# Attention and FFN layer on eight cores: V ahead of Q and K in the front, loads in contiguous pieces, V's bias added on Pool

**Profiler page.** One profiled execution on the slowest core, in us unless ns is written; L12 is line 12 of the kernel. 1 busy time (PEld: TensorE's weight loads), 2 busy tenths in 40 slices (PEclk: granted clock), 3 DMA queues, 4 the chain that ended last, 5 costly groups with the idle time before them and its releaser, 6 DMA issues.

```text
span 312.1 us, 4266 instructions; the slowest of 8 cores (307.6 to 312.1 us)
## 1 busy us (share of the span) xinstructions
PE 283.9 (91%) x1308; PEld 121.6 (39%) x1334; DVE 184.8 (59%) x308; ACT 123.8 (40%) x199; POOL 125.5 (40%) x90
## 2 busy tenths in 40 slices
PE   7543699999999999999999999999999999999980
PEld 3110244444444333334444444444444444444430
DVE  0222107521232787887797797787787787776572
ACT  2100622302230222344654654555555555552363
POOL 1000000093000124278845845844944944946340
PEclk9955599999997899999999999999999999999997
DMA  5999998079990135445357559557557555441333
GB/s 120 300 312 336 330 313 271 3 100 147 254 343 7 32 62 57 79 78 103 101 103 202 168 102 205 159 111 204 163 106 204 166 103 138 121 82 68 101 101 137
DMA packets 63846, 47.51 MB, mean 152 GB/s; under 512 B 51770, under 2 KB 52922, under 8 KB 63824
## 3 DMA queue, kind: packets, MB, share of 16 engines
q1 hardware_dynamic: 60928, 40.64, 49.4%
q0 software_dynamic: 2896, 6.60, 9.4%
HBM read 28.67 MB, written 8.39 MB: 119 GB/s over the span
## 4 chain that ended last, share of the span: by engine, by line
PE 82%; DMA 7%; SPq 4%; DVE 2%; issue 2%; ACT 1%; ACTq 0%; DVEq 0%
PE PB L382 36%; PE PB L281 18%; PE PB L395 15%; DMA BCOL<-bcols 6%; PE PB L358 5%; PE PB L361 2%; PE PB L272 2%; PE PB L274 2%; SPq L170 1%; PE PB L373 1%; SPq L165 1%; DMA x1t<-x1b 1%; SPq L167 1%; DVE M L482 1%; PE PB L316 1%
## 5 line engine op out<-in xcount | busy, mean ns | idle before, releaser
L382 PE MATMUL PB<-VH,pt 128*128 128x512 bf16 x500 | 112.8, 379 | 0.7 <-issue 0.2
L382 PEld LDWEIGHTS PB<-VH,pt 128*128 128x128 bf16 x512 | 48.8, 98 | 60.7 <-issue 4.0
L281 PE MATMUL PB<-WV,XT 128*128 128x512 bf16 x250 | 62.3, 404 | 9.8 <-ACT KT L619 7.0
L395 PE MATMUL PB<-WEFF,x1t 128*128 128x512 bf16 x251 | 57.3, 379 | 1.4 <-DMA x1t<-x1b 1.2
L738 POOL TENSOR_SCALAR ring<-ring,R,NM 128x1024 f32<-128x1024 f32 x16 | 19.2, 1198 | 70.0 <-ACT x1b L647 70.0
L476 DVE TENSOR_TENSOR VH<-PB,BVB 128x512 bf16<-128x512 f32 x32 | 21.4, 688 | 40.0 <-PE PB L281 39.0
L626 ACT ACTIVATE p<-PB,NM 128x2048 bf16<-128x2048 f32 x16 | 31.5, 1967 | 30.3 <-DVE NM L484 30.2
L281 PEld LDWEIGHTS PB<-WV,XT 128*128 128x128 bf16 x256 | 25.4, 102 | 45.0 <-issue 19.9
L741 POOL TENSOR_TENSOR ring<-ring,BB 128x1024 f32<-128x1024 f32 x16 | 37.7, 2356 | 2.4
L733 POOL TENSOR_TENSOR ring<-ring,VT 128x1024 f32<-128x1024 f32 x16 | 37.6, 2351 | 2.4
L482 DVE TENSOR_REDUCE M<-PB 128x1 f32<-128x2048 f32 x16 | 36.6, 2290 | 2.1 <-PE PB L361 2.1
(11 more groups left out here) (70 smaller groups left out, 193.3 us busy)
## 6 DMA issues: line engine op xcount, KB each, us to landing
out<-ring SPq DMA_DIRECT2D x15, 512.0 KB, 2.9
stg<-xT SPq DMA_DIRECT2D x6, 1024.0 KB, 17.0
stg<-wvT SPq DMA_DIRECT2D x4, 1024.0 KB, 18.2
ring<-x POOLq DMA_DIRECT2D x8, 512.0 KB, 21.2
ring<-x SPq DMA_DIRECT2D x8, 512.0 KB, 4.5
stga<-xT SPq DMA_DIRECT2D x4, 512.0 KB, 10.6
WEFF<-WT POOLq DMA_DIRECT2D x8, 256.0 KB, 10.9
WQS<-wqkT SPq DMA_DIRECT2D x4, 288.0 KB, 9.4
```

Source lines behind the costliest of these rows:

```text
L281: return te.matmul(bank(VBANK[u]), XT[:, c * S + t * 128:c * S + (t + 1) * 128], WV[:, c * D + n * 512:c * D + (n + 1) * 512], start=(c == ...
L382: ins = te.matmul(bank(4 + n), PT[i % 4][:, c * 128:(c + 1) * 128], VH[:, c * D + n * 512:c * D + (n + 1) * 512], start=(c == 0), stop=(c ...
L395: ins = te.matmul(bank(6 + n), X1T[i % 4][:, c * 128:(c + 1) * 128], WEFF[:, c * D + n * 512:c * D + (n + 1) * 512], start=(c == 0), stop= ...
```

**Timings so far.**

- time, median of 3 runs: 313.92 us
- span of the profiled execution, slowest core: 312.1 us (other cores from 307.6)
- TensorE matmuls busy: 283.9 us, 91%
- VectorE busy: 184.8 us, 59%
- ScalarE busy: 123.8 us, 40%
- Pool busy: 125.5 us, 40%
- mean granted TensorE clock, slowest core: 0.946 of full speed
- HBM read, written: 28.67 MB, 8.39 MB

**Computes.**

```python
q = x @ w_q.T + b_q                      # 2048 x 129
k = x @ w_k.T + b_k                      # 2048 x 129
v = x @ w_v.T + b_v                      # 2048 x 1024
attn = softmax(q @ concat(k_0, k).T)     # 2048 x 2049
x = layernorm(x + (x + attn @ concat(v_0, v)))
lilora = up_aux @ (lora_up @ (lora_down @ down_aux))
h = x @ W.T + b + x @ lilora.T
x = layernorm(x + (x + h))
```

**Patch.** x and the V weights are laid out on the host in pieces of 128 partitions x 1024 floats, one piece for two chunks of the inner dimension and 512 columns, so that each partition of a piece is contiguous in memory. The weights of Q and K are two contiguous halves and come after the V weights. V is computed first: the eight row tiles of the first 1024 rows with the first column half, then with the second, then Q and K blocks and the rest of V. The warming matmuls go from 30 to 18, and 4 more stand after each of three early steps. The evacuation of V is a plain copy; V's bias is added by Pool, half of it to each x tile and with the extra value corrected for it.

```diff
-NWARM = 30
+NWARM = 18
+NFILL = 4
-VU = [(t, n) for t in range(NT) for n in range(2)]
-VBANK = [2, 3, 4, 5, 6, 7, 0, 1] + [4 + u % 4 for u in range(16)] + [4 + u % 2 for u in range(8)]
+VU = ([(t, 0) for t in range(8)] + [(t, 1) for t in range(8)]
+      + [(t, n) for t in range(8, NT) for n in range(2)])
+VBANK = [u % 8 for u in range(16)] + [4 + u % 4 for u in range(8)] + [4 + u % 2 for u in range(8)]
...
 # SyncE
-            for p in range(4):
-                sy.dma_start(WQS[:, 2 * p * WQ:(2 * p + 2) * WQ].rearrange("p (c w) -> p c w", c=2),
-                             wqkT_v[:, 2 * p:2 * p + 2, :]).then_inc(q_wqk[p], 16)
-                sy.dma_start(STG0[p][:, :].rearrange("p (c w) -> p c w", c=2),
-                             xT_v[:, 2 * p:2 * p + 2, 0:512]).then_inc(q_x0[p], 16)
-            for p in range(4):
-                sy.dma_start(STG[2 + p][:, :].rearrange("p (c w) -> p c w", c=2),
-                             wvT_v[:, 2 * p:2 * p + 2, :]).then_inc(q_wv[p], 16)
+            def load_x(k, slot):
+                sy.dma_start(STG[slot][:, :], xP_d[k, :, :]).then_inc(q_xp[k], 16)
+            def load_wv(k, slot):
+                sy.dma_start(STG[slot][:, :], wvP_d[k, :, :]).then_inc(q_wv[k], 16)
+            for p in range(4):
+                load_x(p, p)
+                load_wv(p, 4 + p)
+            for p in range(4):
+                load_x(4 + p, 8 + p)
+            for p in range(4):
+                sy.wait_ge(a_xp, p + 1)
+                load_wv(4 + p, p)
+            for h in range(2):
+                sy.dma_start(WQS[:, 4 * h * WQ:4 * (h + 1) * WQ],
+                             wqkP_d[h, :, :]).then_inc(q_wqk[h], 16)
             sy.dma_start(BCOL[:, :], bcols_d[:, :]).then_inc(q_bcol, 16)
+            for p in range(4):
+                sy.wait_ge(v_wv, p + 1)
+                load_x(8 + p, 4 + p)
+            for p in range(4):
+                sy.wait_ge(v_xp, p + 1)
+                load_x(12 + p, 8 + p)
...
 # TensorE
+            def vblocks(us, p):
+                if p < 3:
+                    for c in (2 * p, 2 * p + 1):
+                        for u in us:
+                            vmm(u, c)
+                else:
+                    for u in us:
+                        vmm(u, 6)
+                        vmm(u, 7).then_inc(t_v, 1)
             def vfirst():
+                for p in range(4):
+                    te.wait_ge(a_xp, p + 1)
+                    te.wait_ge(v_wv, p + 1)
+                    vblocks(range(0, 4), p)
+                    if p < 3:
+                        warm(NFILL)
+                for p in range(4):
+                    te.wait_ge(v_xp, p + 1)
+                    vblocks(range(4, 8), p)
+                for p in range(4):
+                    te.wait_ge(a_wv, p + 1)
+                    if p == 0:
...
                     else:
+                        vblocks(range(8, 16), p)
...
             warm(NWARM)
-            qk0()
             vfirst()
+            qk(0)
             qk(1)
-            for u in range(8, 16):
-                vunit(u)
+            te.wait_ge(a_xp, 8)
+            vunit(16)
             qk(2)
-            for u in range(16, 18):
-                vunit(u)
+            vunit(17)
             qk(3)
             vunit(18)
...
 # VectorE
             def vevac(u):
-                ve.tensor_tensor(VH[:, t * D + n * 512:t * D + (n + 1) * 512],
-                                 bank(VBANK[u]), BVB[:, n * 512:(n + 1) * 512],
-                                 OP.add).then_inc(v_v, 1)
+                ve.tensor_copy(VH[:, t * D + n * 512:t * D + (n + 1) * 512],
+                               bank(VBANK[u])).then_inc(v_v, 1)
...
 # Pool
+            def add_bv(i):
+                g.wait_ge(q_x[i], 16)
+                g.tensor_tensor(RING[i % NS][:, :], RING[i % NS][:, :], BVB[:, :],
+                                OP.add).then_inc(g_xb, 1)
             def add_sink(i):
+                add_bv(i)
                 g.wait_ge(v_rl, i + 1)
-                g.wait_ge(q_x[i], 16)
...
+            g.tensor_tensor(V0B[:, :], V0B[:, :], BVB[:, :], OP.subtract).then_inc(g_dv, 1)
+            g.wait_ge(g_dv, 1)
+            g.tensor_scalar(BVB[:, :], BVB[:, :], 0.5, None, OP.mult).then_inc(g_dv, 1)
+            g.wait_ge(g_dv, 2)
...
 # host
+def pieces(a, blocks):
+    v = a.reshape(blocks, 512, 4, 2, 128).transpose(0, 2, 4, 3, 1)
+    return np.ascontiguousarray(v.reshape(blocks * 4, 128, 1024))
```

More of the change, by code:

```diff
@@ L34, in build_nc @@
     x_d = nc.dram_tensor("x", [S, D], F32, kind="ExternalInput")
-    xT_d = nc.dram_tensor("xT", [D, S], F32, kind="ExternalInput")
-    wqkT_d = nc.dram_tensor("wqkT", [D, WQ], F32, kind="ExternalInput")
+    xP_d = nc.dram_tensor("xP", [16, 128, 1024], F32, kind="ExternalInput")
+    wqkP_d = nc.dram_tensor("wqkP", [2, 128, 4 * WQ], F32, kind="ExternalInput")
     bcols_d = nc.dram_tensor("bcols", [128, 3], F32, kind="ExternalInput")
-    wvT_d = nc.dram_tensor("wvT", [D, D], F32, kind="ExternalInput")
+    wvP_d = nc.dram_tensor("wvP", [8, 128, 1024], F32, kind="ExternalInput")
     bvb_d = nc.dram_tensor("bvb", [128, D], F32, kind="ExternalInput")
@@ L50, in build_nc @@
     out_d = nc.dram_tensor("out", [S, D], F32, kind="ExternalOutput")
-    xT_v = xT_d.rearrange("(c p) s -> p c s", p=128)
-    wqkT_v = wqkT_d.rearrange("(c p) s -> p c s", p=128)
-    wvT_v = wvT_d.rearrange("(c p) s -> p c s", p=128)
     top = [16512]
@@ L72, in build_nc @@
     o_stg = region(49152)
-    STG0 = [at(f"stga{i}", 1024, F32, o_stg + i * 4096) for i in range(4)]
-    STG = [at(f"stg{i}", 2048, F32, o_stg + i * 8192) for i in range(6)]
+    STG = [at(f"stg{i}", 1024, F32, o_stg + i * 4096) for i in range(12)]
     PT = [at(f"pt{i}", S, BF16, o_stg + i * 4096) for i in range(4)]
@@ L129, in build_nc @@
     sem = nc.alloc_semaphore
[L131 to L134, removed]
+    q_wqk = [sem(f"q_wqk{i}") for i in range(2)]
+    q_xp = [sem(f"q_xp{i}") for i in range(16)]
+    q_wv = [sem(f"q_wv{i}") for i in range(8)]
     q_bcol, q_bvb, q_v0b, q_bb, q_k0, q_sel = (
@@ L145, in build_nc @@
     t_lora, t_ct, t_pv, t_ffn = (sem(n) for n in ("t_lora", "t_ct", "t_pv", "t_ffn"))
-    v_init, v_x0, v_wv, v_xc, v_v, v_sink, v_nm = (
-        sem(n) for n in ("v_init", "v_x0", "v_wv", "v_xc", "v_v", "v_sink", "v_nm"))
+    v_init, v_xp, v_wv, v_v, v_sink, v_nm = (
+        sem(n) for n in ("v_init", "v_xp", "v_wv", "v_v", "v_sink", "v_nm"))
     v_rl, v_y, v_ag1, v_weff, v_z, v_ag2 = (
         sem(n) for n in ("v_rl", "v_y", "v_ag1", "v_weff", "v_z", "v_ag2"))
-    a_wqk, a_wv, a_xc, a_qk, a_e2, a_qr, a_exp, a_ps = (
-        sem(n) for n in ("a_wqk", "a_wv", "a_xc", "a_qk", "a_e2", "a_qr", "a_exp", "a_ps"))
+    a_wqk, a_wv, a_xp, a_qk, a_e2, a_qr, a_exp, a_ps = (
+        sem(n) for n in ("a_wqk", "a_wv", "a_xp", "a_qk", "a_e2", "a_qr", "a_exp", "a_ps"))
     a_lora, a_ln1, a_r1, a_n1, a_x1b, a_ln2, a_r2, a_n2, a_out = (
@@ L156, in build_nc @@
                          "a_out"))
-    g_vt, g_xs, g_x1, g_yb = (sem(n) for n in ("g_vt", "g_xs", "g_x1", "g_yb"))
+    g_dv, g_xb, g_vt, g_xs, g_x1, g_yb = (sem(n) for n in ("g_dv", "g_xb", "g_vt", "g_xs", "g_x1", "g_yb"))
     with nc.Block() as blk:
@@ L169, in _ @@
             for p in range(4):
-                sy.dma_start(STG[2 + p][:, :].rearrange("p (c w) -> p c w", c=2),
-                             wvT_v[:, 2 * p:2 * p + 2, :]).then_inc(q_wv[p], 16)
-            sy.dma_start(BCOL[:, :], bcols_d[:, :]).then_inc(q_bcol, 16)
[L173 to L191, removed]
+                load_x(4 + p, 8 + p)
+            for p in range(4):
+                sy.wait_ge(a_xp, p + 1)
+                load_wv(4 + p, p)
@@ L193, in _ @@
             sy.dma_start(V0B[:, :], v0b_d[:, :]).then_inc(q_v0b, 16)
+            sy.dma_start(BVB[:, :], bvb_d[:, :]).then_inc(q_bvb, 16)
             sy.dma_start(BB[:, :], bb_d[:, :]).then_inc(q_bb, 16)
@@ L243, in warm @@
                     te.matmul(bank(7), WZ[:, 0:128], WZ[:, :], start=True, stop=True)
-            def qk0():
-                for p in range(4):
[L247 to L256, removed]
             def qk(sc):
                 bq, bk = (2, 3) if sc % 2 == 1 else (0, 1)
-                if sc == 1:
-                    te.wait_ge(v_v, 2)
+                if sc == 0:
+                    te.wait_ge(a_wqk, 2)
+                    te.wait_ge(v_v, 10)
+                elif sc == 1:
+                    te.wait_ge(v_v, 12)
                 elif sc == 2:
-                    te.wait_ge(v_v, 8)
+                    te.wait_ge(a_qk, 2)
                 else:
-                    te.wait_ge(a_qk, 2 * (sc - 2) + 2)
+                    te.wait_ge(v_xp, 8)
+                    te.wait_ge(a_qk, 4)
                 for c in range(ND):
[L267 to L270, removed]
                     rhs = XT[:, c * S + sc * 512:c * S + (sc + 1) * 512]
@@ L284, in vmm @@
                                  start=(c == 0), stop=(c == ND - 1))
-            def vfirst():
```

(105 more changed lines are left out.)

**Forecast.** The front was taken as bound by TensorE waiting for data; 3.3 us earlier, 9.1 us less work and 3.0 us of slow clock gone made about 15 us, giving 299.5 us, range 296 to 305.

**Effect.** New time over old: 0.9562, so faster.

The kernel after takes 299.92 us (median of 4 runs, 298.6 to 301.38) against 313.96 us before on the same chip. The ratio is 0.9562, 95% interval 0.953 to 0.9595: 14.0 us, or 4.4%, faster.

A forecast was written before the change was run, and what follows sets the result against it.

The forecast's parts named there:

- Where the time lay: Front: TensorE, waiting for data, gets through only about 22 of 320 matmuls before 33.8 us; savings there should move the end.
- The wait for BCOL: Front: evacuation of the first Q and K block waits 19.75 us for BCOL behind V weights; the new order removes this.
- The layout of the loads: Front loads: bytes stay the same, and arrival is estimated at 0.33 MB/us from two casts of V weights.
- V ahead of Q and K: Front: the new order lets V start on the first 1 MB; no separate gain was given for it.
- The sum: Front: 3.3 us earlier, 9.1 us less work (42 matmuls) and 3.0 us of slow clock gone, about 15 us.
- The slow clock: Restart at 33.83 us: 57 matmuls take 15.27 us instead of 12.3, a loss of 3.0 us, counted as gained.
- Pool: Tile loop: an addition of about 2.35 us per row tile fits into Pool's wait for x1b, 4.4 us per tile.
- the rival: Tile loop: Pool's additions hold up each tile by 1 us or more, about 316 us; chance of slower 0.03.

**Why the prediction was right.**

The forecast was 299.5 us (296 to 305), and 299.92 was measured. The main cause of the gain is that TensorE waits far less in the front: the median core ends it 15.6 us earlier, and about half of the gain is the wait for one small load. The terms are right in the main, but that they meet the time within 0.4 us is in part luck.

- **Where the time lay: right, and the main cause.** I said that before 33.8 us TensorE stood waiting for data and for BCOL, that nothing stopped it afterwards, and that a gain there would reach the end. The median core reaches the first of the small matmuls that end the front (the sink matmuls, with the same work ahead of them in both kernels) at 76.7 us instead of 92.3, and the kernel is 14.0 us faster. The gain is TensorE's front: useful matmuls for V from 8.39 us on instead of 24.11, and on the slowest core from 23.10 us without a stop.
- **The wait for BCOL: right, half of the gain.** With nothing but the 1.5 KB BCOL load moved to the head of the old kernel's queue, it took 307.18 us against 314.35: 7.2 us (5.8 to 8.5 by the interval). In the old order that load landed at 32.3 us behind 7.3 MB of weights and x, the evacuation of Q and K waited for it, and two of V's banks waited for the evacuation.
- **The layout of the loads: a term that was missing, and luck that it did no harm.** I wrote that bytes stay the same and took one rate, 0.33 MB/us, from the old trace; the host layout did not enter. With the old rows of 2 KB put back into the new kernel for all loads it took 305.95 us, 6.0 more, and the queue moved 281 and 282 GB/s per core from 8 to 24 us instead of 318 and 339, with the DMA engines nearly as busy. With old rows for x alone it took 305.26 us. The rate that I took came from the V weights, which were whole rows of 4 KB already; it holds for the new kernel because all its loads are contiguous. The same sum would have given 299.5 us for the new order with old rows, where 305.95 was measured. In the old order, BCOL first and contiguous together gave 304.84 us, so there the layout was worth about 2.3 us more.
- **V ahead of Q and K: a small cause, if any.** The sum counted matmuls left, not their order. With the first block of Q and K put back ahead of V, and the fillers (warming matmuls between the first steps) with it, the new kernel took 302.58 us, so the order is worth about 2.7 us; the intervals just overlap.
- **The sum: right in size, by a slightly different path.** I expected 256 matmuls left at 30.5 us instead of 298 at 33.8, and 3.0 us of slow clock gone, 15.4 us in all, with the data setting TensorE's pace until then. On the slowest core the data came sooner than I put it (the cast of the last of the first 4 MB was done at 21.4 us, of the next 2 MB of x at 27.8), and TensorE, held back by one stop, the slow clock and the fillers, set the pace itself from 16.24 us. The kernel after has 296 left at 23.10 us (320 minus 24); 34 more fit until 30.5 at 0.216 us each, which leaves 262. Against 298 left at 33.83 us that is 10.7 us earlier, 0.4 us less work, and the 3.0 us of slow clock that followed: 14.1 us. The first sink matmul on those two cores (the slowest before and after) moved from 92.6 to 78.9 us, 13.7. Their spans differ by only 12.4 us, because the core that is slowest after ran the rest 1.3 us slower; so 14.1 meeting the 14.0 of the times is partly luck.
- **The slow clock: not quite gone.** I counted 3.0 us of it as gained. On the slowest core, after the stop of 5.10 us for the second piece of V weights, the granted clock was 0.57 of full speed from 16 to 20 us, and eight matmuls took 3.35 us there instead of 1.73: 1.6 us lost before 23.10 us. The Trainium skill (TensorE: Matmul & The Clock Gate, Part 1) says that the throttled clock is the default and activity releases it; the trace agrees with this fall after a stop.
- **Pool: right.** I said that its addition of 2.35 us per tile fits into its wait for x1b. It took 2356 ns, the wait fell from 70.0 to 36.6 us, and from 100 to 280 us TensorE waited 0.4 us in all, for VectorE. With the bias back in VectorE's evacuation the kernel took 302.67 us, not less; so the rival, Pool's additions delaying each tile by 1 us or more, did not come about.

How the 14.0 us divide beyond the 7.2 for BCOL can't be given as one sum, since the parts overlap: contiguous loads are worth about 2.3 us with the old order and 6.0 with the new one. Read the other way, the new order with its smaller pieces and the bias on Pool is worth 1.2 us more than BCOL first while the old rows stay (305.95 against 307.18, with overlapping intervals), and 4.9 with contiguous loads (299.92 against 304.84): most of what the new order gains, it gains only together with the layout. The column halves, the fillers and the shorter warm-up were not tried alone.

**What to carry to other kernels.**

Follow the first long wait of the front back to its load: a tiny operand issued behind megabytes can hold the matmuls as long as the megabytes do, and moving it is one line. Where the front is bound by arrival, count the matmuls that each landed piece makes possible, and lay the pieces out contiguously on the host. Before taking a rate from a trace, see which row lengths it was measured on.

**What the runs showed that was not expected.**

- Rows of 2 KB, cut out of rows of 8 KB for x and of 4 KB for the V weights, moved at 281 and 282 GB/s per core in the two stretches from 8 to 24 us; 4 KB per partition in one piece moved at 318 and 339, with the DMA engines busy 94% of the time or more in both, on the mean of the cores. The Trainium skill (DMA: Bandwidth & Descriptors, section Latency and other measured facts) tells of slower copies where rows lie at large powers of two apart and advises padding that distance or laying tiles out contiguously. Its figures are for distances of 512 KiB and more, so the runs here agree with the second advice and not with a figure; whether length or distance of the rows counts, no run here shows.
- The mean over the cores hides two groups. With old rows for all loads, cores 0, 3, 5 and 7 moved 296 to 303 GB/s from 8 to 24 us and cores 1, 2, 4 and 6 only 259 to 268, and the first sink matmul came between 78.7 and 87.5 us; with contiguous pieces all eight moved 319 to 336 and reached it between 75.8 and 78.9. Since the slowest core is what counts, the spread costs time besides the mean. What sets the two groups apart, no run here shows.
- Which core is the slowest hangs on the clock after the sink matmuls as well as on the front. The stretch from 78 to 94 us of the kernel after, on its slowest core:

```profile
78.00:94.00 16.00, 16.00 (x71) 6.73 (x70) 6.95 (x9) 1.99 (x3) 0.00 (x0) 0.68 0.20 79
```

  and on core 2, its fastest:

```profile
78.00:94.00 16.00, 15.79 (x84) 6.98 (x87) 10.73 (x14) 2.60 (x4) 4.29 (x3) 1.00 0.35 101
```

  The first had the granted clock at 0.68 on average (0.50 from 84 to 88 us, the lower level of 1.2 GHz), the second at 1.00, and from the sinks to the last FFN matmul they took 213.1 and 208.7 us. In both, TensorE had just done the 32 sink matmuls of one column each. The kernel before has the same difference between its cores (211.8 and 208.7 us on cores 2 and 0), so this does not explain the change, but 4.4 us between the cores hang on it.
